# The opening stage of a four-layer graph kernel: loads over two queues, the weight product ahead of the transposes, and moved column, split and count work

## The diff under test

- The load of x's blocks 0 to 3 is cut in two: blocks 0 and 1 are the first transfer issued by SyncE, blocks 2 and 3 the first one that ScalarE issues; Wk also goes out from ScalarE. SyncE issues Wq, the identity and the small columns behind its part of x, and then waits until both parts of x have landed before it issues the rest.
- TensorE begins with five idle products in place of eight. The weight product then goes to two banks, one half each, with a semaphore step for each half; both weight columns, the small bias product and one idle product stand ahead of `make_t`, in a new order with the transposes.
- ScalarE splits the weight product by halves. VectorE writes the low part of the first half ahead of z, and of the second half behind z. The statistics of x's first blocks stand ahead of the copies of the columns.
- VectorE writes the column of raw_b (`rcol_set`) ahead of the second group's statistics; ScalarE splits raw_b ahead of T's high part.
- A score waits for the low part of T by halves.
- The r_all column of each block moves from VectorE to ScalarE.
- `weights1`, run as one piece behind step 4, is run as two pieces, behind steps 6 and 9.
- The first two counts of nonzero entries move behind T's last high part (steps 10 and 11), the others run one pair each two steps from step 13 to 30; the reciprocal of the degrees moves from step 32 to 36.

```diff
@@ -276,7 +276,7 @@
                                                 sems("mb_mm", 2))
         phi, pf, plo, agg = sem("phi"), sems("pf", 2), sem("plo"), sems("agg", 2)
         bv_add, rinv_set = sem("bv_add"), sems("rinv_set", 2)
-        idle_set = sem("idle_set")
+        idle_set, r_set = sem("idle_set"), sem("r_set")
         nz_set, nz_sum, rdeg_set = sem("nz_set"), sem("nz_sum"), sem("rdeg_set")
         g_mm, ghi, glo, h_mm, h1hi, h1lo, sx_set = (
             sem(n) for n in ("g_mm", "ghi", "glo", "h_mm", "h1hi", "h1lo", "sx_set"))
@@ -326,11 +326,11 @@
                 at_ = slice(gi * BANK, gi * BANK + CW[gi])
                 sp.dma_start(adjT_sb[:, j0:j1, at_], adjT[:, j0:j1, at_]).then_inc(signal, 16)
+            x_part(0, 2, x_in[0])
+            weight(wq_sb, wq, w_in)
+            sp.dma_start(ident[:, :], eye).then_inc(ident_in, 16)
             sp.dma_start(cols_sb[:, :, :], cols).then_inc(cols_in, 16)
-            x_part(0, 4, x_in[0])
-            weight(wq_sb, wq, w_in)
-            weight(wk_sb, wk, w_in)
-            sp.dma_start(ident[:, :], eye).then_inc(ident_in, 16)
+            sp.wait_ge(x_in[0], 32)
             x_part(4, 8, x_in[1])
             weight(raw_b[:, :, 0:D], wvT, wv_in)
             x_part(8, NB - 1, x_in[2])
@@ -511,6 +511,9 @@
                 bank = (B3 if a else B0).values[b % 2]
                 act.wait_ge(v_mm[a], b + 1)
                 dst = v3[0:rows(b), b, :] if a else v_hi[0:rows(b), b, 0:D]
+                if a == 0:
+                    act.activation(r_all[0:rows(b), b:b + 1], ps[0:rows(b), bank, D:D + 1], ACT.Identity,
+                                   bias=bqc[0:rows(b), 0:1]).then_inc(r_set, 1)
                 act.activation(dst, ps[0:rows(b), bank, 0:D], ACT.Copy).then_inc(vhi[a], 1)
             def exps(n):
@@ -568,41 +571,44 @@
                 act.activation(e_left[:, b0:b1], sx[:, b0:b1, 1], ACT.Exp, scale=SLOPE).then_inc(el_set, 1)
-            act.wait_ge(gq_mm, 1)
-            split(0, wa_hi[:, :, 0:D], ps[:, 3, :].rearrange("p (c n) -> p c n", c=C), HALF_SCALE)
+            act.dma_start(x_sb[:, 2:4, :], x[2 * P:4 * P, :].rearrange("(b p) d -> p b d", p=P)).then_inc(x_in[0], 16)
+            act.dma_start(wk_sb, wk.rearrange("(c p) n -> p c n", p=P)).then_inc(w_in, 16)
+            for m in range(C):
+                act.wait_ge(gq_mm, m + 1)
+                split(0, wa_hi[:, m, 0:D], ps[:, 7 - 4 * m, m * D:(m + 1) * D], HALF_SCALE)
             for b in range(4):
                 h_hi(b, 0)
-            act.wait_ge(bqk_set, 1)
-            t_hi_part(0, 0)
             act.wait_ge(wv_in, 16)
             act.wait_ge(rcol_set, 1)
             split(1, wb_hi[:, :, :], raw_b[:, :, :])
+            act.wait_ge(bqk_set, 1)
+            t_hi_part(0, 0)
             act.wait_ge(zd, 4)
             z(4, 0)
             for s in range(NB):
                 if 1 <= s and s + 3 < NB:
                     h_hi(s + 3, 0)
                 values(s, 0)
-                if s >= 9:
-                    nonzero(s - 9)
-                    degree(s - 9)
                 if s + 5 < NB:
                     z(s + 5, 0)
                 if s == 6:
                     t_hi_part(1, 0)
                 if s == 9:
                     t_hi_part(2, 0)
+                if s == 10:
+                    nonzero(0)
+                    degree(0)
             for s in range(NB, NT + 13):
                 if s >= 13:
                     exps(s - 13)
-                if s < 13:
-                    nonzero(s - 9)
-                    degree(s - 9)
-                elif s < 27:
+                if s == 11:
+                    nonzero(1)
+                    degree(1)
+                elif 13 <= s < 31:
                     if s % 2:
-                        nonzero((s - 13) // 2 + 4)
+                        nonzero((s - 13) // 2 + 2)
                     else:
-                        degree((s - 13) // 2 + 4)
+                        degree((s - 13) // 2 + 2)
                 if 33 <= s < 37:
                     z(s - 33, 1)
                 if 36 <= s < 40:
@@ -820,9 +826,9 @@
         @block.vector
         def _(dve):
-            def split_lo(k, dst, src, hi, scale=None):
-
-                dve.wait_ge(whi[k], 1)
+            def split_lo(k, dst, src, hi, scale=None, count=1):
+
+                dve.wait_ge(whi[k], count)
                 if scale is None:
                     dve.tensor_tensor(dst, src, f(hi), ALU.subtract).then_inc(wlo[k], 1)
                 else:
@@ -871,7 +877,6 @@
                 r, bank = rows(b), B0.values[b % 2]
                 dve.wait_ge(vhi[0], b + 1)
-                dve.tensor_scalar(r_all[0:r, b:b + 1], ps[0:r, bank, D:D + 1], bqc[0:r, 0:1], None, ALU.add)
                 dve.tensor_tensor(v_lo[0:r, b, 0:D], ps[0:r, bank, 0:D], f(v_hi[0:r, b, 0:D]), ALU.subtract).then_inc(vlo, 1)
             def add(n):
@@ -896,6 +901,7 @@
                 if a == 0:
                     r = r_all[:, gi * PER:gi * PER + k]
                     dve.wait_ge(mx_red[0], gi + 1)
+                    dve.wait_ge(r_set, last_of(gi))
                     dve.tensor_tensor(mxr[:, gi % 2, 0:k], mxr[:, gi % 2, 0:k], r, ALU.add).then_inc(mx_sum, 1)
                     dve.wait_ge(mx_sum, gi + 1)
                     dve.tensor_tensor(mx[:, gi % 2, 0:k], mxr[:, gi % 2, 0:k], r, ALU.subtract).then_inc(mx_set[0], 1)
@@ -972,64 +978,65 @@
             dve.memset(sx[:, :, :], 0.0)
             dve.memset(zz[:, :, :], 0.0)
             dve.memset(rs1[:, :], 1.0)
+            def first_stats(gi):
+                dve.wait_ge(x_in[gi], 16 if gi == 1 else 32)
+                for b in blocks(gi):
+                    stats(b, 0)
+                for b in blocks(gi):
+                    aggr(b, 0)
+
+            first_stats(0)
             dve.wait_ge(cols_in, 16)
             for c in range(C):
                 dve.tensor_copy(bq_rep[:, c, :], bq_col[:, c:c + 1].broadcast_to((P, P)))
             dve.tensor_copy(raw_a[:, :, D + 2:D + 3], cols_sb[:, 3, :].unsqueeze(2))
             dve.tensor_copy(raw_a[:, :, D + 3:WA], cols_sb[:, 5, :].unsqueeze(2)).then_inc(prep_v, 1)
-
-            def first_stats(gi):
-                dve.wait_ge(x_in[gi], 32 if gi == NG - 1 else 16)
-                for b in blocks(gi):
-                    stats(b, 0)
-                for b in blocks(gi):
-                    aggr(b, 0)
-
-            first_stats(0)
+            dve.wait_ge(gq_mm, 1)
+            split_lo(0, wa_lo[:, 0, 0:D], ps[:, 7, 0:D], wa_hi[:, 0, 0:D], HALF_SCALE, 1)
             dve.wait_ge(ln, 1)
             for b in range(4):
                 dve.tensor_scalar(z_buf[:, b, :], x_sb[:, b, :], mr_all[:, b, 1:2], mr_all[:, b, 0:1], ALU.mult,
                                   ALU.add).then_inc(zd, 1)
-            dve.wait_ge(gq_mm, 1)
-            split_lo(0, wa_lo[:, :, 0:D], ps[:, 3, :].rearrange("p (c n) -> p c n", c=C), wa_hi[:, :, 0:D], HALF_SCALE)
+            split_lo(0, wa_lo[:, 1, 0:D], ps[:, 3, D:2 * D], wa_hi[:, 1, 0:D], HALF_SCALE, 2)
             for b in range(4):
                 h_lo(b, 0)
             dve.wait_ge(bcol_mm, 1)
             dve.tensor_scalar(bqk[:, :], ps[:, 5, 0:C], HALF_SCALE, None, ALU.mult)
             dve.tensor_scalar(bqc[:, :], ps[:, 5, C:C + 1], HALF_SCALE, None, ALU.mult).then_inc(bqk_set, 1)
+            dve.wait_ge(rcol_mm, 1)
+            dve.wait_ge(wv_in, 16)
+            dve.tensor_scalar(raw_b[:, :, D:D + 1], ps[:, 6, 0:C].unsqueeze(2), HALF_SCALE, None,
+                              ALU.mult).then_inc(rcol_set, 1)
             first_stats(1)
             t_lo_part(0, 0)
-            dve.wait_ge(rcol_mm, 1)
-            dve.tensor_scalar(raw_b[:, :, D:D + 1], ps[:, 6, 0:C].unsqueeze(2), HALF_SCALE, None,
-                              ALU.mult).then_inc(rcol_set, 1)
             split_lo(1, wb_lo[:, :, :], raw_b[:, :, :], wb_hi[:, :, :])
             first_stats(2)
             z_junk = s_sb[:, 14, 0:D]
-            def weights1():
+            def weights1(c):
                 dve.wait_ge(asa_in, 16)
                 dve.wait_ge(wsa_in, 16)
                 dve.wait_ge(bcol_mm, 1)
-                for c in range(C):
-                    for s in range(2):
-                        wait(dve, wlr_set, 2 * c + s)
-                        dve.tensor_tensor_reduce(z_junk, raw_a[:, c, 0:D], asa_sb[:, 1 - s, :], 1.0, 0.0, ALU.mult, ALU.add,
-                                                 wlr[:, c, s:s + 1]).then_inc(wlr_set, 1)
-                dve.wait_ge(wlr_set, 4)
-                dve.tensor_copy(raw_a[:, :, D:D + 2], wlr[:, :, :]).then_inc(wext_set, 1)
+                for s in range(2):
+                    wait(dve, wlr_set, 2 * c + s)
+                    dve.tensor_tensor_reduce(z_junk, raw_a[:, c, 0:D], asa_sb[:, 1 - s, :], 1.0, 0.0, ALU.mult, ALU.add,
+                                             wlr[:, c, s:s + 1]).then_inc(wlr_set, 1)
+                if c == C - 1:
+                    dve.wait_ge(wlr_set, 4)
```

(37 more changed lines are left out.)

## What the kernel has to compute

```python
def _L0_gnn_ref(x, spatial_encoding, edge_encoding, Wq, bq, Wk, bk, Wv, bv):
    q = x @ Wq.T + bq
    k = x @ Wk.T + bk
    v = x @ Wv.T + bv
    a = q @ k.T * scale + spatial_encoding + edge_encoding   # both encodings are adj
    return softmax(a, axis=-1) @ v
...
h = maximum(_layernorm(x), 0.0)
x = x + _L0_gnn_ref(h, adj, adj, Wq, bq, Wk, bk, Wv, bv)
# then L1 (two gated sums over adj, one with weights from exp of a score),
# L2 (a sum over adj != 0, divided by the column count of it) and L3 (masked attention)
```

## The kernel as it stood

| what | value |
|---|---|
| median of three runs | 415.6 us (414.38 to 415.62) |
| the profiled execution | 415.22 us, its span 413.4 us |
| PE, PEld, DVE, ACT, POOL busy | 394.8, 355.2, 329.1, 220.7, 89.5 us |
| chain that ended last | PE 72%, DVE 17%, issue 6%, ACT 2%, POOL 1% |
| DMA busy share in the first 34 us | about 1.0, 283 to 389 GB/s from 2 us on |
| granted TensorE clock, mean | 0.996 of full speed |

### Its profile

How to read it: one execution, slowest core, us unless ns; L and a number is a source line. 1 busy time by engine, 2 the same in 40 slices (tenths; PEclk the granted TensorE clock), 3 DMA queues, 4 the chain that set the end, 5 groups by cost and what they waited for, 6 DMA issues and landing times.

```text
span 413.4 us, 7338 instructions
## 1 busy us (share of the span) xinstructions
PE 394.8 (95%) x2534; PEld 355.2 (86%) x2534; DVE 329.1 (80%) x761; ACT 220.7 (53%) x454; POOL 89.5 (22%) x105
## 2 busy tenths in 40 slices
PE   8999999999899999999989999999999999999995
PEld 6787779989889989999989989997887788889863
DVE  4799789989895756998998989765758778798763
ACT  1453799975777567786777893254232311122330
POOL 1191000000110233233031001051010034324552
PEclk9999999999999999999999999999999999999998
DMA  8993000000000001000000000000000000010011
GB/s 249 376 377 120 2 0 2 2 0 2 1 2 0 2 0 52 2 2 0 3 2 0 2 1 2 2 1 2 0 2 0 2 1 0 2 51 2 0 52 33
DMA packets 10300, 13.96 MB, mean 34 GB/s; under 512 B 644, under 2 KB 7192, under 8 KB 10264
## 3 DMA queue, kind: packets, MB, share of 16 engines
q1 hardware_dynamic: 10264, 13.49, 9.6%
HBM read 12.10 MB, written 1.39 MB: 33 GB/s over the span
## 4 chain that ended last, share of the span: by engine, by line
PE 72%; DVE 17%; issue 6%; ACT 2%; POOL 1%; DVEq 0%; POOLq 0%; ACTq 0%
PE ps L1798 9%; PE ps L1517 9%; PE ps L1512 8%; PE ps L1513 8%; PE ps L309 6%; PE ps L311 6%; PE ps L310 6%; PE ps L1431 4%; PE ps L1725 3%; PE ps L1724 3%; PE ps L1754 2%; DVE m_sb L915 2%; PE ps L1536 2%; DVE s_sb L885 2%; DVE p_lo L929 1%
## 5 line engine op out<-in xcount | busy, mean ns | idle before, releaser
L1512 PE MATMUL ps<-v_hi,p_hi 128*128 128x258 f32 (+3 forms) x242 | 64.5, 297 | 1.1 <-DVE x_sb L941 0.7
L1513 PE MATMUL ps<-v_lo,p_hi 128*128 128x258 f32 (+3 forms) x242 | 61.0, 281 | 0.0
L1798 PE MATMUL ps<-v,w_ring 128*128 128x256 f32 (+3 forms) x242 | 58.0, 385 | 1.3 <-DVE w_ring L1330 0.8
L1798 PEld LDWEIGHTS ps<-v,w_ring 128*128 128x128 f32 (+3 forms) x242 | 43.2, 186 | 11.1 <-DVE w_ring L1330 4.5
L376 POOL TENSOR_TENSOR mr_all<-mr_all,mhalf 128x4 f32<-128x4 f32 (+1 forms) x12 | 13.3, 1106 | 173.6 <-DVE mr_all L847 173.6
L1512 PEld LDWEIGHTS ps<-v_hi,p_hi 128*128 128x128 f32 (+3 forms) x242 | 44.6, 184 | 3.5 <-ACT p_hi L520 1.6
L808 ACT ACTIVATE s_sb<-s_sb 128x512 f32<-128x512 f32 (+3 forms) x30 | 17.3, 575 | 53.9 <-DVE s_sb L923 53.9
L1513 PEld LDWEIGHTS ps<-v_lo,p_hi 128*128 128x128 f32 (+3 forms) x242 | 44.7, 185 | 0.5
L453 POOL TENSOR_TENSOR total<-total,s_sb 128x512 f32<-128x512 f32 (+3 forms) x27 | 30.6, 1134 | 65.2 <-DVE w_ring L1330 65.2
L1517 PE MATMUL ps<-v_hi,p_lo 128*128 128x258 f32 (+3 forms) x242 | 40.4, 285 | 2.1 <-DVE p_lo L929 1.7
L923 DVE TENSOR_TENSOR s_sb<-s_sb,ps 128x512 f32<-128x512 f32 (+3 forms) x63 | 38.4, 611 | 0.8 <-PE ps L1499 0.7
(11 more groups left out here) (228 smaller groups left out, 1049.5 us busy)
## 6 DMA issues: line engine op xcount, KB each, us to landing
adjT_sb<-in_adjT_dram SPq DMA_DIRECT2D x1, 2816.0 KB, 16.5
adjT_sb<-in_adjT_dram SPq DMA_DIRECT2D x3, 768.0 KB, 9.7
adjT_sb<-in_adjT_dram SPq DMA_DIRECT2D x1, 1815.0 KB, 20.9
out_dram<-x_sb SPq DMA_DIRECT2D x10, 128.0 KB
x_sb<-in_x_dram SPq DMA_DIRECT2D x2, 512.0 KB, 5.2
adjT_sb<-in_adjT_dram SPq DMA_DIRECT2D x1, 512.0 KB, 11.4
rows_sb<-in_rows_dram SPq DMA_DIRECT2D x1, 385.0 KB, 11.0
s_sb<-in_wq_dram SPq DMA_DIRECT2D x1, 256.0 KB, 3.9
```

What stands on the lines that cost most here:

```text
L1512: pe.matmul(out_ap, left_[0][0:k, n % RING, mine], right_[0][0:k, j, 0:cols_], start=(j == 0), stop=False)
L1513: pe.matmul(out_ap, left_[0][0:k, n % RING, mine], right_[1][0:k, j, 0:cols_], start=False, stop=False)
L1798: ins = pe.matmul(ps[0:rows(b), SUMS3[gi][b % PER], 0:D], w_ring[0:k, n % RING, mine], v3[0:k, j, :], start=(j == 0), stop=(j == NB - 1))
```

## A guess before measuring

No engine is full in the opening: waits set T's start, then TensorE and VectorE run nearly without a break, so an earlier start reaches the end. 2.0 + 0.8 + 0.8 + 0.6 = 4.2; 415.6 - 4.2 = 411.4 us, within 409.2 to 414.0.

## Measured

The edit saved 1.0% of the run time.

The changed kernel takes 410.94 us (410.51 to 411.61, four runs) beside 415.59 us for the kernel before (four runs): ratio 0.9897, 95% interval 0.988 to 0.9915. The profiled execution took 410.53 us, its span is 408.7 us against 413.4, so 4.7 us of span went. Seventeen later runs of the kernel before had a median of 414.98 us; against that one the gain is 4.0 us and not 4.65.

A forecast was written before the change was run, and what follows sets the result against it.

The forecast's parts named there:

- The opening: From the start to T's first products: shorter waits and a sooner x bring T forward by about 2.0 us.
- the weight product runs inside the norm's wait, so VectorE's idle 1.21 us goes: In the opening, behind z: VectorE no longer stands idle for the weight product's high part, counted at 1.2 us.
- half of the low part moves ahead of z, where it costs nothing if the weights are there by then: In the opening: half of VectorE's 0.69 us writing the weight product's low part leaves the chain, counted at 0.3 us.
- two queues bring x 0.5 us sooner: At the opening's loads: x, whose transfer its statistics wait for, lands about 0.5 us sooner over two queues.
- The scores by halves and the earlier split of the values' weight: Behind T: TensorE's 0.78 us wait for the low parts goes; with the earlier weight split, counted at 0.8 us.
- Layer 1's columns: Later, where VectorE was held by these columns: TensorE's 0.94 us wait goes as they move into slack, counted at 0.8 us.
- The counts: At T's last high part, behind ScalarE's counts: 0.6 us gained of VectorE's 2.29 us wait, as TensorE had scores meanwhile.
- The strongest way to the other side: In the opening: weights land no sooner, z starts about 1.4 us later, time about 417 us; chance of slower 0.05.
- the later gains: Behind the opening: gains of about 1.7 us, still lost in VectorE's full loop if the way to the other side holds.

## Afterwards

### Why the prediction was right, and which of its terms were off

The prediction said 411.4 us, faster by 4.2 us in four terms; measured were 410.94 us and a gain of 4.65 us (4.0 us against the median of 17 later runs of the kernel before, 414.98 us). **The main cause of the gain is that four stretches in the first 50 us in which the kernel did not advance became shorter, and that nearly all of that lead lasted to the end.** By the traces the lead over the kernel before was 1.82 us when T's products start, 2.65 at the second score, 3.79 behind the place of layer 1's columns, 4.79 behind the turned maxima (where the running maxima of a column group are transposed), 4.47 at the end of the second column group, and 4.7 at the end of the span. With the later moves undone the kernel took 413.19 us, with these moves alone 412.75 us, against 414.98 us before: the gains of 1.8 and 2.2 us add up to 4.0.

1. *The opening, forecast at 2.0 us up to T's start: 1.82 us, but 1.33 and 1.15 us in the two other kernels with the same opening.* The step "the weight product runs inside the norm's wait, so VectorE's idle 1.21 us goes" held in all three. What it left out is what the product had waited for. In the profiled execution of before the weights landed at 8.0 us, and the eight idle products ran up to the weight product at 8.16, so that its trace does not tell the two apart; but with the later moves alone, whose opening is that of before, the weights landed at 6.5 us and the product still started at 8.47, right behind the eight idle products. With five idle products and nothing else changed, it waited for the weights, at 6.68 us, and T started 1.27 us earlier in that execution; the time of that kernel (ratio 0.9993, 0.998 to 1.0006) bears out no gain of that size. The loads count as well: with them put back in the changed kernel, the product started at 7.02 us in place of 5.96, T at 12.27 in place of 11.14, and the kernel took 411.84 us in place of 410.94.

   The step "half of the low part moves ahead of z, where it costs nothing if the weights are there by then" held for the execution of the changed kernel that was profiled, and hardly elsewhere. In the new order z waits for that half, and T follows the weight product by 5.2 us: products at 5.96, 6.40, 6.56 and 7.02 us gave T at 11.14, 11.63, 11.81 and 12.27, in the changed kernel, with the later moves undone, with GpSimd's additions held back besides, and with the loads put back. The norm was done at 7.77, 7.76, 7.62 and 8.09 us, and z started at 7.90, 8.40, 8.57 and 9.03, so the half cost about 0.1 us in the first and 0.6 to 0.9 in the others. That the term came so near 2.0 us is in part the luck of one execution. The part "two queues bring x 0.5 us sooner" was a little too large: x's statistics began 0.42 us sooner (4.34 against 4.76), z 0.31 us sooner (7.90 against 8.21).

2. *The scores by halves and the earlier split of the values' weight, forecast at 0.8 us: 0.83 us.* The lead grew from 1.82 to 2.65 us between T and the second score. It grew by 0.81 to 0.83 us in every kernel with this part and by nothing in the ones without it. The move of the r_all column to ScalarE went in with the opening and was not run alone; the lead stands still at 2.65 us from the second to the seventh score, so no gain of it shows there.

3. *Layer 1's columns, forecast at 0.8 us: 1.14 us.* The prediction counted 0.8 of TensorE's wait of 0.94 us, and put the wait down to VectorE being held by layer 1's columns. With the moves alone the lead grew there by 1.16 us. The columns were only a part of the cause: VectorE's operations that read two tensors of SBUF take longer beside GpSimd's additions, 1.25 us in place of 0.69 for a running maximum, 0.96 in place of 0.42 for a column product. With the columns left in place and GpSimd's additions held until they are written, TensorE's wait of 1.2 us vanished, and the kernel with the changed opening went from 413.19 us (ratio 0.9957) to 411.73 us (0.9929). So the columns or the additions can stand there, but not both. The same collision eats an earlier start: with the new loads and five idle products alone, GpSimd added from 22.6 to 32 us, about when it did before, while VectorE's loop came 1.5 us sooner; three of the four column products took 0.83 us or more, and of the lead of 1.47 us 0.72 were left. Moving the columns behind steps 6 and 9 takes them out of that stretch.

4. *The counts, forecast at 0.6 us: 1.0 us.* The prediction counted 0.6 of the 2.29 us that VectorE stood behind ScalarE's counts, as TensorE had scores to run meanwhile. What reached TensorE before was a wait of 0.65 us at the turned maxima. The lead grew by 0.80 us there and by another 0.20 up to score 13, and as much with the moves alone (0.99 us). The counts were not run apart from the columns; the split between the two is read from where the lead grows. That terms 3 and 4 came out larger than forecast, and the first term smaller in two of three executions, means that the sum of 4.2 us is nearer to the measured gain than its terms are.

The strongest way to the other side said: the weights land no sooner than before, z is held 1.4 us, and the time is 417 us. Tried with the loads put back, z was held, until 9.03 us, 0.8 us later than before; but T still started 0.69 us earlier than before, since z was followed by only half of the low part and by no wait, and the kernel took 411.84 us. Nor were the later gains lost (the prediction puts them at about 1.7 us here, while its own sum has 2.2): the lead there grew from 0.69 us at T to 3.65 us behind the turned maxima. The way was wrong in its premise that the weights land near 8 us whenever these loads are used; here they landed at 7.0.

### What to carry to other kernels

Before giving a wait to a load, look at what the waiting engine runs right up to it: products that only fill time can hold the real work back as well as a transfer can. Follow a lead by the same event in both traces, stage by stage; each place where it grows or shrinks names a term. Then hold the lead of one pair of executions against the times of many: here a lead of 1.2 us stood in a trace where the times showed none. An earlier start changes which operations run side by side, so work that sits just behind a foreign burst on a neighbouring engine should be moved with it.

### What the runs showed of the hardware

VectorE operations with both inputs in SBUF took up to 0.56 us longer beside GpSimd's additions (running maximum 0.69 to 1.25 us, column product 0.42 to 0.96), while those with one input in PSUM and one in SBUF did not change. In the changed kernel, while GpSimd adds (21.37 us on):

```profile
22.20 1.15 DVE L921 TENSOR_TENSOR m_sb<-m_sb,s_sb 128x512 f32<-128x512 f32 x1
23.27 0.41 DVE L880 TENSOR_TENSOR v_lo<-ps,v_hi 128x256 fp32r<-128x256 f32 x1
...
23.94 0.67 DVE L890 TENSOR_TENSOR s_sb<-ps,adjT_sb 128x512 f32<-128x512 f32 x1
...
29.72 0.69 DVE L921 TENSOR_TENSOR m_sb<-m_sb,s_sb 128x512 f32<-128x512 f32 x1
```

The maximum at 29.72 us, at the end of the additions of ten blocks, is back at 0.69 us; the score's addition from PSUM takes 0.67 us amid them. The Trainium skill (SBUF — State Buffer, "Who interferes with whom") states that a VectorE instruction with two inputs in SBUF contends with a GpSimd instruction that reads SBUF, and that one with at most one SBUF input doesn't, outside the 2-port performance modes. These traces agree on the first and, for inputs of which one lies in PSUM, on the second. A copy of 128x4 from SBUF to SBUF, though, took 0.57 us in place of 0.17 where it met an addition (at 33.14 us in the kernel before, the addition running from 32.75 to 33.68); which mode it ran in no run shows.

The granted clock reads 1.00 (the 2.4 GHz level) from 0 to 20 us with eight idle products and with five, also where TensorE then stood 0.74 us for the weights. Yet the matmuls of the idle products did not run at one rate in that stretch: the first ones start 0.43 us apart and take 634 ns each, the last ones 0.21 us apart and 379 ns. The rate doubled at about 5 us with five idle products alone and at about 8 us with the moves alone; in the changed kernel it did so near 5.5 us, and with the later moves undone not before 6.4. So the five idle products took 4.16 us in the one and 4.63 in the other, and the weight product behind them started at 5.96 and at 6.40. What doubled the rate no row shows.

With the same program order the second weight landed between 4.3 and 5.8 us behind its issue in four kernels with the loads of before; a plan that leaves less than 1.5 us of slack to one landing can come out either way.
